# A state-space block with an FP4 feed-forward part: VectorE's queue reordered, and the exponentials of two tiles' running sums taken together from one bank

### Which function is being tuned?

```python
xn = layernorm(x)                         # x: 16 sequences x 1024 x 256
# Mamba2 branch, on layernorm(xn):
z, xBC, dt_raw = split(u @ l2norm(in_proj_w).T * 256 ** -0.5)
xBC = silu(conv4(xBC) + conv_b);  dt = softplus(dt_raw + dt_bias)
cum = cumsum(dt * A)                      # running sums within a chunk
att = (C @ B.T) * exp(cum_i - cum_j) * dt_j      # j <= i
y = att @ x + exp(cum) * (C @ state) + D * x
g = y * silu(z);  out1 = (g * rsqrt(mean(g * g) + 1e-5) * rms_w) @ l2norm(out_proj_w).T
# feed-forward branch; q() rounds to FP4 by blocks of 16:
h = silu(q(xn) @ q(w_gate).T) * (q(xn) @ q(w_up).T);  out2 = q(h) @ q(w_down).T
return x + out1 + out2
```

### What was edited?

"cum" becomes two jobs instead of four: one bank takes the running sums of two tiles, and ScalarE takes one exponential of 512 columns for both. The order of PE's and ACT's work follows (seg, seg, cum; PE still does the same matmuls). A block has 70 jobs instead of 72, so banks fall differently; the last output takes its bank before its square sum. On DVE, the maximum of the absolute values of xn (x_peaks) goes ahead of u2t_lo, the rounding of tile 2 ahead of the end of the time steps, and the rounding of the next block's tile 0 ahead of the last root-mean-square and output.

```diff
--- before.py
+++ after.py
@@ -317,11 +317,16 @@
         output_jobs(2)
         ffn_jobs(0)
         h_turn_jobs(3)
+        def decay_jobs(c):
+            for t in (2 * c, 2 * c + 1):
+                job("seg", t, of_next=True)
+            job("cum", c, of_next=True)
+
         scan_in_jobs(0)
-        for t in range(TILES):
-            job("seg", t, of_next=True)
-            job("cum", t, of_next=True)
-        output_jobs(TILES - 1)
+        decay_jobs(0)
+        decay_jobs(1)
+        job("out", TILES - 1)
+        job("sumsq", TILES - 1)


         a_in, a_out = 0, MT * DIM
@@ -446,7 +451,7 @@
         xraw_done = signal("xraw_done", XT)
         tap3_done = signal("tap3_done", XT)
         decay_done = signal("decay_done", TILES)
-        carry_done = signal("carry_done", TILES)
+        carry_done = signal("carry_done", 2)
         zs_done = signal("zs_done", ZT)
         xc_done = signal("xc_done", XT)
         xd_done = signal("xd_done", ZT)
@@ -484,10 +489,11 @@
                 bank.read_by["gate", t, j] = (sg_done, 2 * t + j)
                 bank.read_by["up", t, j] = (h_done, 2 * t + j)
                 bank.read_by["ht", t, j] = (ht_done, 2 * t + j)
-            for name, by in (("seg", decay_done), ("cum", carry_done), ("xtok", xdt_done), ("score", bw_done),
+            for name, by in (("seg", decay_done), ("xtok", xdt_done), ("score", bw_done),
                              ("sumsq", rq_done), ("out", out_done)):
                 bank.read_by[name, t] = (by, t)

+            bank.read_by["cum", t // 2] = (carry_done, t // 2)
             bank.read_by["y", t, 0] = (state_done, t)
             bank.read_by["y", t, 1] = (yd_done, t)

@@ -650,23 +656,24 @@
                 nc.tensor.matmul(banks[b][:, 0:HEADS * TILES], upto[:, :], da[:, :, 0:TILES], start=True,
                                  stop=True).then_inc(bank.filled_sem[b], 1)

-            def log_decays(at):
+            def log_decays(at, c):

                 pe.wait_ge(*sum_hi_done.at(at))
                 pe.wait_ge(*sum_lo_done.at(at))
-                for t in range(TILES):
+                for t in (2 * c, 2 * c + 1):
                     b = bank.of("seg", t)
                     pe.wait_ge(*bank.emptied(at, "seg", t))
                     nc.tensor.matmul(banks[b][:, :], tile_row[:, t], sums[:, :, :].rearrange("k h i -> k (h i)"),
                                      start=True, stop=False)
                     nc.tensor.matmul(banks[b][:, :], ident_r[:, :], never_r[:, :].unsqueeze(1).broadcast_to((P, HEADS, P)),
                                      start=False, stop=True).then_inc(bank.filled_sem[b], 1)
-                    b = bank.of("cum", t)
-                    pe.wait_ge(*bank.emptied(at, "cum", t))
+                b = bank.of("cum", c)
+                pe.wait_ge(*bank.emptied(at, "cum", c))
+                for t in (2 * c, 2 * c + 1):
                     for odd in range(2):
-                        mm = nc.tensor.matmul(banks[b][:, 0:PAIRS * P], own_cols[:, t, odd], sums[:, odd::2],
-                                              start=(odd == 0), stop=(odd == 1))
-                    mm.then_inc(bank.filled_sem[b], 1)
+                        mm = nc.tensor.matmul(banks[b][:, t % 2 * PAIRS * P:(t % 2 + 1) * PAIRS * P], own_cols[:, t, odd],
+                                              sums[:, odd::2], start=(odd == 0), stop=(odd == 1))
+                mm.then_inc(bank.filled_sem[b], 1)

             def scan_in(at, h, t):
                 cols = slice(t * P, (t + 1) * P)
@@ -747,7 +754,8 @@
             turn(start, "q", xn, xq_done)
             ffn_up(start, 0)
             scan_in(start, 0, 0)
-            log_decays(start)
+            log_decays(start, 0)
+            log_decays(start, 1)

             for names in bank.first:
                 if names:
@@ -792,7 +800,8 @@
                 h_turn(at, 3)
                 if more:
                     scan_in(nxt, other, 0)
-                    log_decays(nxt)
+                    log_decays(nxt, 0)
+                    log_decays(nxt, 1)
                 output(at, TILES - 1)

             blocks(pe, body)
@@ -894,21 +903,23 @@
                 act.activation(sums[0:TILES].rearrange("k h i -> k (h i)"), banks[b][0:TILES, :],
                                ACT.Copy).then_inc(sum_hi_done.sem, 1)

-            def decays(at, ts):
+            def decays(at, t):
                 act.wait_ge(*less_sum_done.at(at))
                 act.wait_ge(*att_done.at(at.plus(-1)))
                 act.wait_ge(*bw_done.at(at.plus(-1)))
+                b = bank.of("seg", t)
+                act.wait_ge(*bank.filled(at, "seg", t))
+                for m in range(HEADS):
+                    ins = act.activation(decay[:, t, m], banks[b][:, m * P:(m + 1) * P], ACT.Exp, bias=less_sum[:, m, t:t + 1])
+                ins.then_inc(decay_done.sem, 1)
+
+            def carries(at, c):
                 act.wait_ge(*ce_done.at(at.plus(-1)))
                 act.wait_ge(*kept_done.at(at.plus(-1)))
-                for t in ts:
-                    b = bank.of("seg", t)
-                    act.wait_ge(*bank.filled(at, "seg", t))
-                    for m in range(HEADS):
-                        ins = act.activation(decay[:, t, m], banks[b][:, m * P:(m + 1) * P], ACT.Exp, bias=less_sum[:, m, t:t + 1])
-                    ins.then_inc(decay_done.sem, 1)
-                    b = bank.of("cum", t)
-                    act.wait_ge(*bank.filled(at, "cum", t))
-                    act.activation(carry[:, t].rearrange("p c i -> p (c i)"), banks[b][:, 0:PAIRS * P], ACT.Exp).then_inc(carry_done.sem, 1)
+                b = bank.of("cum", c)
+                act.wait_ge(*bank.filled(at, "cum", c))
+                act.activation(carry[:, 2 * c:2 * c + 2].rearrange("p t c i -> p (t c i)"), banks[b][:, :],
+                               ACT.Exp).then_inc(carry_done.sem, 1)

             def score_out(at, t):
                 b = bank.of("score", t)
@@ -966,7 +977,10 @@
             silu_x(start, 0, range(XT))
             gates(start, 0)
             score_out(start, 0)
-            decays(start, range(TILES))
+            for c in range(2):
+                decays(start, 2 * c)
+                decays(start, 2 * c + 1)
+                carries(start, c)
             h_round(start, 0)
             skips(start, 0)

@@ -1016,9 +1030,13 @@
                 h_turned(at, 3)
                 if more:
                     score_out(nxt, 0)
-                    decays(nxt, (0,))
+                    decays(nxt, 0)
+                    carries(nxt, 0)
                     h_round(nxt, 0)
-                    decays(nxt, range(1, TILES))
+                    decays(nxt, 1)
+                    decays(nxt, 2)
+                    decays(nxt, 3)
+                    carries(nxt, 1)
                     skips(nxt, other)

             blocks(act, body)
@@ -1127,7 +1145,7 @@
                 pool.wait_ge(*bank.filled(place, "y", last, 1))
                 pool.tensor_tensor(att[:, t % 2], decay[:, t], scm[:, t % 2].unsqueeze(1).broadcast_to((P, HEADS, P)),
                                    ALU.mult).then_inc(att_done.sem, 1)
-                pool.wait_ge(*carry_done.at(at, t))
+                pool.wait_ge(*carry_done.at(at, t // 2))
                 pool.wait_ge(*c_moved.at(at))
                 pool.tensor_tensor(ce[:, t % 2], carry[:, t],
                                    c2[:, t * P:(t + 1) * P].unsqueeze(1).broadcast_to((P, PAIRS, P)),
@@ -1229,10 +1247,12 @@
                     ins = dve.tensor_scalar(xn[:, t], u_in[:, h, t], mv[:, t, 0:1], rstd1[:, t:t + 1], ALU.subtract, ALU.mult)
                 ins.then_inc(xn_done.sem, 1)

-            def x_scales(at):
+            def x_peaks(at):
                 dve.wait_ge(*xn_done.at(at))
                 dve.tensor_reduce(xs[:, :], xn.rearrange("p t (b e) -> p (t b) e", e=FP4), AX.X, ALU.max,
                                   apply_absolute_value=True).then_inc(xamax_done.sem, 1)
+
+            def x_scales(at):
                 dve.wait_ge(*xamax_done.at(at))
                 dve.tensor_scalar(xs[:, :], xs[:, :], SIXTH, 1e-12, ALU.mult, ALU.max).then_inc(xs_done.sem, 1)
                 dve.wait_ge(*xs_done.at(at))
@@ -1252,6 +1272,7 @@
             norm_stats(start, 0)
             norm_second(start)
             norm_apply(start, 0)
+            x_peaks(start)
             x_scales(start)
             x_to_grid(start)

@@ -1526,17 +1547,18 @@
                 with_skip(at, 1)
                 carry_on(at, h, 1)
                 if more:
+                    x_peaks(nxt)
                     rest(nxt, "u", u2t, u2t_hi_done, u2t_done, bank.filled(at, "z", ZT - 1))
                 rms(at, 0)
                 if more:
                     x_scales(nxt)
                     steps_in(nxt)
                 output(at, h, 0)
+                h_to_grid(at, 2)
                 if more:
                     steps_out(nxt)
                     x_to_grid(nxt)
```

(6 more changed lines are left out.)

### What did one profiled run look like?

How to read it: one execution, slowest core, us unless ns; L and a number is a source line. 1 busy time by engine, 2 the same in 40 slices (tenths; PEclk the granted TensorE clock), 3 DMA queues, 4 the chain that set the end, 5 groups by cost and what they waited for, 6 DMA issues and landing times.

```text
span 2528.8 us, 44623 instructions
## 1 busy us (share of the span) xinstructions
PE 2329.2 (92%) x14146; PEld 1959.4 (77%) x14146; DVE 2041.4 (81%) x3782; ACT 1419.3 (56%) x2996; POOL 1352.8 (53%) x1284
## 2 busy tenths in 40 slices
PE   0599999999999999999999999999999999999998
PEld 0488787787877888778787878878888787878887
DVE  7788787887888888787897878888787897878884
ACT  0455556555656546556556556646556656556653
POOL 1055455565555556455556455556455555555555
PEclk9899999999999999999999999999999999999999
DMA  2000000000000000000000000000000000000000
GB/s 78 13 6 18 23 22 23 5 22 19 22 23 22 6 23 18 23 22 23 5 22 19 22 23 22 14 14 18 23 22 23 13 14 20 21 23 22 22 5 17
DMA packets 44453, 50.17 MB, mean 20 GB/s; under 512 B 3820, under 2 KB 39408, under 8 KB 44144
## 3 DMA queue, kind: packets, MB, share of 16 engines
q1 hardware_dynamic: 42104, 45.82, 6.0%
q10 hardware_dynamic: 2040, 0.54, 0.1%
HBM read 21.19 MB, written 16.78 MB: 15 GB/s over the span
## 4 chain that ended last, share of the span: by engine, by line
PE 65%; DVE 15%; issue 8%; ACT 6%; POOL 1%; DVEq 1%; ACTq 0%; POOLq 0%
PE bank L607 13%; PE bank L622 11%; PE bank L729 11%; PE bank L738 7%; DVE xcs L1408 5%; PE bank L707 4%; PE bank L702 2%; PE bank L594 2%; PE bank L694 2%; PE bank L719 2%; DVE xv L1229 2%; ACT L907 2%; PE bank L677 1%; PE bank L734 1%; PE bank L646 1%
## 5 line engine op out<-in xcount | busy, mean ns | idle before, releaser
L1408 DVE SCALAR_TENSOR_TENSOR xcs<-xraw,cw,xcs 128x512 f32<-128x512 f32 x480 | 435.4, 960 | 3.1 <-ACT xcs L877 3.1
L729 PE MATMUL bank<-wdown_t,ht 128*128 128x256 f32 (+1 forms) x1536 | 382.9, 391 | 27.7 <-DVE less_sum L1393 26.9
L622 PE MATMUL bank<-wgu_hi,xqt_hi 128*128 128x352 f32 x1024 | 347.1, 339 | 9.0 <-ACT arena L911 3.8
L729 PEld LDWEIGHTS bank<-wdown_t,ht 128*128 128x128 f32 (+1 forms) x1536 | 273.5, 191 | 102.3 <-issue 73.9
L622 PE MATMUL bank<-wgu_hi,xqt_lo 128*128 128x352 f32 x1024 | 331.4, 324 | 0.0
L622 PE MATMUL bank<-wgu_lo,xqt_hi 128*128 128x352 f32 x1024 | 331.0, 323 | 0.0
L1097 POOL TENSOR_TENSOR hv<-hv,hrs 128x704 f32<-128x704 f32 x128 | 177.7, 1389 | 209.6 <-DVE hrs L1430 209.6
L848 ACT ACTIVATE sg<-bank 128x352 f32<-128x352 f32 x256 | 114.0, 464 | 304.5 <-PE bank L622 303.7
L1113 POOL TENSOR_TENSOR g<-g,arena 128x512 f32<-128x512 f32 x128 | 184.5, 1442 | 158.9 <-DVE g L1465 158.9
L738 PE MATMUL bank<-wout_t,g 128*128 128x256 f32 x1024 | 252.6, 389 | 0.0
L1102 POOL TENSOR_TENSOR hv<-hv,hs 128x704 f32<-128x704 f32 x128 | 178.9, 1398 | 122.7 <-DVE hv L1437 122.7
(11 more groups left out here) (193 smaller groups left out, 5699.8 us busy)
## 6 DMA issues: line engine op xcount, KB each, us to landing
u_in<-in_L_attn_u SPq DMA_DIRECT2D x32, 512.0 KB, 3.5
out<-u_in SPq DMA_DIRECT2D x32, 512.0 KB, 2.9
arena<-xcs SPq DMA_DIRECT2D x64, 128.0 KB, 2.3
arena<-in_L_attn_in_proj_w SPq DMA_DIRECT2D x1, 1152.0 KB
hv<-in_L_ffn_w_down SPq DMA_DIRECT2D x1, 704.0 KB
arena<-in_L_ffn_w_gate SPq DMA_DIRECT2D x1, 640.0 KB
arena<-in_L_ffn_w_up SPq DMA_DIRECT2D x1, 640.0 KB
g<-in_L_attn_out_proj_w SPq DMA_DIRECT2D x1, 512.0 KB
```

Source lines behind the costliest of these rows:

```text
L622: mm = nc.tensor.matmul(banks[b][:, 0:FH], x[:, k, t * P:(t + 1) * P], wt[:, k, c0:c0 + FH], start=(n == 0), stop=(n == 3 * KT - 1))
L729: nc.tensor.matmul(banks[b][:, DIM:2 * DIM], ht[0:w, t % 2, k, :], wdown_t[0:w, k, :], start=(k == 0), stop=(k == FT - 1))
L1408: dve.scalar_tensor_tensor(out=xc[h][:, m, :], in0=xraw[:, m, j:j + BLOCK], scalar=cw[:, m, j:j + 1], in1=xc[h][:, m, :], op0=ALU.mult, op ...
```

### How fast was the old version?

| what | before |
|---|---|
| median of 3 runs | 2529.51 us (2529.43 to 2531.17) |
| profiled execution: time, span | 2530.57 us, 2528.8 us |
| granted TensorE clock, mean | 0.994 |
| PE busy | 2329.2 us (92%) |
| DVE busy | 2041.4 us (81%) |
| ACT busy | 1419.3 us (56%) |
| POOL busy | 1352.8 us (53%) |
| chain that ended last | PE 65%, DVE 15%, issue 8%, ACT 6% |
| one rounding of h on DVE (L1434, L1437), at 1338.90 us | 0.88 and 0.89 us |

### What was predicted before the run?

The prediction took TensorE (PE), busy for 92% of the span, to bound the kernel. Three of its waits were to give 18.6 + 20 + 24 = 63 us, so 2529.5 - 63 = 2467 us, range 2445 to 2503.

### Faster or slower?

The kernel now needs 3.2% less time.

The changed kernel took 2449.16 us (median of 4 runs, 2446.21 to 2451.74) against 2529.99 us for the kernel before in the same runs: ratio 0.968, 95% interval 0.9663 to 0.9696, some 81 us less. The profiled execution has a span of 2447.0 us at a mean granted clock of 0.995. PE is busy for 2311.4 us (94%), DVE 2018.7 us (82%), ACT 1416.3 us (58%), POOL 1349.8 us (55%).

The account below looks back on a forecast made before the run.

Parts of the forecast that it names:

- The wait of the last sums product: Each block's last sums product waits for transposed B's bank, freed late by DVE; goes whole, 18.6 us over 32 blocks.
- The wait for u2n: At u2n's transposes, 14 times, 23.3 us: rounding tile 0 before the last output brings u2n 1.8 us earlier; 20 us counted.
- The wait for less_sum: At the last but one output, 28 times, 26.9 us: early reduction brings scales and GpSimd's product 1.2 us earlier; 24 us.
- The wait for xcs would stay: Behind the wait at the last but one output: the wait on xcs is also ScalarE's and stays; no gain counted.
- The way to be slower: Early rounding waits for ScalarE; output, store, load, u2n slip 1.8 us in 31 blocks, 56 us: 2567 us; slower 0.07.

### Why was the prediction right, and short by 18 us?

The forecast was 2467 us, range 2445 to 2503 us, as the sum of three waits of PE that the change would empty. The time was 2449.16 us, inside the range and 18 us below its middle. The main cause of the gain: PE is the engine that sets the time (busy for 92% of the span before), and it no longer waits at three places of each or of every second block. With the banks and the single exponential alone the kernel was 29 us faster, with DVE's new queue alone 50 us. Added one after the other, the banks gave 29 us, the early rounding of the next block's tile 0 gave 14, the early reduction 26 and the early rounding of tile 2 12 us, against 18.6, 20, 24 and nothing in the forecast.

- **The wait of the last sums product, priced at its idle time, 18.6 us.** Right mechanism, wrong size, by 10 us. With the merged sums, the single exponential and the new map of banks alone the kernel took 2502.02 us, 29 us less. The idle row was not the whole wait. By the starts of the matmuls around it the wait cost 0.85 us in a block where the row shows 0.56, and 18.6 + 32 x 0.29 = 28 us. The forecast spoke of two products fewer; the products are the same, it is two jobs fewer, which changes who has emptied each bank. Its ground, that the banks then needed were all emptied earlier, also leaves one out: the bank that bw (the weighted B of the scan) empties late now falls to the last square sum, which comes 2.9 us later in PE's queue than the last output and so does not wait.
- **The wait for u2n, priced at 20 of its 23.3 us.** The claim was that DVE's rounding of h in front of the loop's jump delays statistics and u2n, and can be done in idle time ahead of the last output. Right in mechanism: that move alone, on top of the banks, gave 14 us, and DVE's idle time in front of the root-mean-squares fell from 96.6 to 18.3 us by it. At the jumps of the kernel before, the statistics began 9.6 us after the last output; in the changed kernel, where the load of u was in time, they began after some 7.9 us. That is 1.7 us, near the 1.8 us forecast. It was priced too high: 7.9 us of the wait stay, because the load of u, which the forecast named as its condition, now ends last at 5 of the 15 jumps.
- **The wait for less_sum, priced at 24 of its 26.9 us.** The claim was that the reduction moves into DVE's wait for u2t_hi and that GpSimd's product then holds the small dtn for less time. Right: the wait is gone, and DVE's way from dtr (the raw time steps) to less_sum fell from 25.56 to 24.64 us in the blocks of one kind (0.92 us, 1.1 forecast) and from 25.5 to 24.1 us in those of the other. The median of dtn (the small operation that had run beside GpSimd's product) fell from 1720 to 699 ns, and putting the reduction back alone cost 29 us. The size, 24 us, was near the 26 us that the move gave on top of the banks and the first rounding.
- **The early rounding of tile 2, not priced at all.** With it put back alone the kernel took 2461.27 us, 12 us more than the change. With the 10 us of the first term, the 2 us that less_sum was short and the 6 us that u2n was too high this makes the 18 us. Why it is worth so much is in part open. Between the two profiled executions, 9.0 us apart, PE's waits for xcs and for u2n differ by 3.0 us each and the one for less_sum by 2.2 us.
- **The wait for xcs would stay.** Right: 31.2 us before, 28.0 us after.
- **The way to be slower (the rounding holds back the last output, its store and the next load).** It did not come about. After the last bw the rounding ended at 1292.68 us and the square sum that DVE needed next came 0.35 us later, so the rounding lay in idle time:

```profile
1289.75 0.42 DVE L1473 TENSOR_TENSOR bw<-bank,arena 128x256 f32<-128x256 f32 x1 [1.45 <-ACT arena L913]
1290.86 0.89 DVE L1455 SCALAR_TENSOR_TENSOR hv<-he,hv 128x704 f32<-128x704 bf16 x1 [0.69 <-ACT he L933]
1291.79 0.89 DVE L1458 SCALAR_TENSOR_TENSOR hv<-he,hv 128x704 f32<-128x704 bf16 x1
1293.03 0.16 DVE L1505 TENSOR_SCALAR rq<-bank 128x1 f32<-128x1 f32 x1 [0.35 <-PE bank L741]
```

(This is DVE's timeline after the change: start, duration, instruction, idle before and its releaser.)

On GpSimd and DVE together: the product of 1.94 us and the small dtn end within 0.03 us of each other before and after, while dtr, which reads PSUM, ran in 0.17 us beside the product. The Trainium skill, in "GPSIMD Engine Reference", section "8. Key points", says that GpSimd shares its SBUF interfaces with VectorE and contends with instructions "in a 2-port perf mode or with two SBUF inputs". dtn reads SBUF twice and dtr once; this case's trace agrees.

### What carries over to other kernels?

Where one engine is busy for over 90% of the span, list its own waits, and ask of each which queue or which bank ends it; waits at different places of a block added up here (79 us from the two halves of the change apart, 81 us together, each good to some 4 us). Price such a wait by the starts of the instructions around it, against the same steps where nothing is waited for: here 0.85 us where the idle row had 0.56. Compare busy rows only where the instructions stand in the same groups. After PE's waits of 1.7 to 1.9 us for u2n look at the granted clock as well, since behind some of them it fell to the lower of its two levels (1.2 instead of 2.4 GHz) for 3.4 us or so: six times in 15 with the banks' part alone, three times before, once after the change. Where PSUM banks are handed out in rotation, a job costs what the reader of its bank's previous job is late, so the number and order of jobs are worth as much thought as the work in them.

### What did the runs show that was not expected?

DVE's wait in front of h at the loop's jump was not a fixed price. Before, the chain of DVE's work has 3.66 us of issue between its last instruction ahead of the jump (at 1339.81 us) and the next, and DVE's waits have 46.2 us of such idle time in 15 jumps. From the last output to the next h it took 5.88 us (1338.04 to 1343.92 us). After the change it took 3.90 us, and the idle time there is put down to PE (2.96 us at 1298.76 us) or to ACT, no longer to issue. In the blocks without a jump the same stretch is 3.08 us before, with no idle time in front of h, and 3.88 us after, with 2.9 us of it. So the jump cost 2.8 us before and nothing that can be seen after, where h waits as long for its inputs without a jump. Of the two explanations, a jump reached earlier and a stall that shrank, the runs do not tell which has more part in it. The Trainium skill, in "Runtime: NRT & Kernel Launch", section "Instruction fetch mechanics", says that a taken branch out of the fetched window forces a DMA fetch before execution goes on; the 3.66 us here agree with a stall at the jump, though no run here shows the fetch itself.

The load of u is the new limit at some jumps. The chain after the change, in one of them (start, us, what):

```profile
1294.86 0.50 DVE u_in L1513
...
1295.95 3.35 DMA out<-u_in
...
1299.56 4.50 DMA u_in<-in_L_attn_u
...
1304.08 0.06 DVE stats L1228
```

The statistics began 9.22 us after the last output there, and PE waited 1.37 us for u2n. At the next jump, with the last output at 1441.03 us, they began after 8.05 us and PE did not wait. DVE's statistics in these two blocks and in the one between them:

```profile
1304.08 1.41 DVE L1228 BATCH_NORM_STATS2 stats<-u_in 128x6 f32<-128x256 f32 x4 [1.60 <-DMA u_in<-in_L_attn_u]
...
1376.42 1.41 DVE L1228 BATCH_NORM_STATS2 stats<-u_in 128x6 f32<-128x256 f32 x4 [0.17 <-DMA u_in<-in_L_attn_u]
...
1449.08 1.08 DVE L1228 BATCH_NORM_STATS2 stats<-u_in 128x6 f32<-128x256 f32 x3 [0.43 <-DMA u_in<-in_L_attn_u]
```

The same 512 KB took 4.50 us from issue in the late block and 3.77 us in the other (1445.31 to 1449.08). The late jumps are not scattered: in the changed kernel they are every second one from 421 to 1586 us, and none behind that. How often the load is late differs from program to program, by one trace of each: PE's wait for u2n was 7.9 us in the change (5 late jumps), 10.9 us without tile 2's early rounding (7) and 17.6 us with two exponentials (11). Those two kernels were 12 and 10 us slower than the change, and 3.0 and 9.7 us of that are this wait. So a difference of ten microseconds between two of these kernels need not lie in the work that was changed. What makes the load late was not found.
